# Layer prologues: modulation matmuls that wait for their weights alone, issued earlier in TensorE's stream

### Which function is being tuned?

```python
def adaln(x, e, w, b):                      # layer 0, three times
    gamma, beta = split(e @ w.T + b, 2)
    return ln(x) * (1 + gamma) + beta
# layer 0: self-attention with rope, cross-attention, GELU feed-forward, each after adaln
# layer 1: routed experts
nx = ln(x) * ln_gamma + ln_beta
combined = concat([nx, attention(nx, ctx), broadcast(cond)])
probs = softmax(combined @ router_W + router_b)
h = silu(combined @ e_w1 + e_b1)            # three experts
routed = sum((h @ e_w2 + e_b2) * probs)
g = sigmoid(silu(combined @ gate_w1 + gate_b1) @ gate_w2 + gate_b2)
x = x + g * (routed @ out_w + out_b)
# layer 2
shift_a, scale_a, gate_a, shift_m, scale_m, gate_m = split(silu(cond) @ W_mod + b_mod, 6)
# ... self-attention, cross-attention, GELU feed-forward; x += gate * branch
# layer 3: nine such rows from silu(cond) @ w_ada + b_ada;
# windowed self-attention, top-16 cross-attention, SwiGLU
```

### What does the change do?

The modulation weights get a semaphore of their own, `pw_loaded`; `loaded` then stands for the two bias loads alone. The modulation matmuls leave `prepare(L)` and become `modulations(L)`, which waits for `pw_loaded` only. For layers 1 and 3 they are issued inside the stream of the layer before, in the last slot before the last down matmuls (after the last up matmuls). For layers 0 and 2 they stand at the head of the layer. Layer 2's modulation weights ("third layer's") are loaded at the last batch's attention products of layer 1 in place of after its last `x`. VectorE waits for `loaded` after the statistics and the normalisation of the first batch and no longer ahead of them. Layer 2's gate rows, 512 columns a batch, alternate between banks `S[1]` and `S[2]`, so that two batches can be under way.

```diff
--- before.py
+++ after.py
@@ -245,7 +245,8 @@
         other = [0, 4, 0, 0, TILES]
         atts = [2, 0, 2, 1, 1]
         lns = [3, 1, 4, 1, 2]
-        loaded = prog("loaded", [0] * 5, [3] * 4 + [0], unit=16)
+        pw_loaded = prog("pw_loaded", [0] * 5, [1] * 4 + [0], unit=16)
+        loaded = prog("loaded", [0] * 5, [2] * 4 + [0], unit=16)
         w_loaded = prog("w_loaded", [0] * 5, [1] * 4 + [0], unit=16)
         w_rest = prog("w_rest", [0] * 5, [1] * 4 + [0], unit=16)
         first_in = sem("first_in")
@@ -434,6 +435,10 @@
 
             return [4, 6, 7, 8][b]
 
+        def gate_bank(L, b, g):
+
+            return S[1 + (b % 2 if L == 2 else g // 512)]
+
         def up_at(n):
 
             return 27 + (2 * n + 1) * 3 // 4
@@ -472,9 +477,10 @@
                 if L == 2:
 
                     sp.wait_ge(pv_done.handle, pv_done.at(1, B - 1, KC))
+                sp.dma_start(stk[:, 0:pw], ins[f"pw{L}"]).then_inc(pw_loaded.handle, 16)
+                if L == 2:
                     sp.dma_start(W[:, 0:first], ins["w2"][:, 0:first]).then_inc(w_loaded.handle, 16)
                     sp.wait_ge(x_done.handle, x_done.at(1, B - 1, 1))
-                sp.dma_start(stk[:, 0:pw], ins[f"pw{L}"]).then_inc(loaded.handle, 16)
                 if L in (1, 3):
                     sp.dma_start(W[:, 0:first], ins[f"w{L}"][:, 0:first]).then_inc(w_loaded.handle, 16)
 
@@ -674,7 +680,7 @@
                 if L == 0:
                     pool.wait_ge(ropeT_ready, 2)
                 if L >= 2:
-                    pool.wait_ge(loaded.handle, loaded.before(L, 3))
+                    pool.wait_ge(loaded.handle, loaded.before(L, 2))
                     pool.sem_inc(passed, 1)
                 step.reset()
                 if L in (0, 2):
@@ -1150,9 +1156,9 @@
         def _(pe):
             mm = pe.matmul
 
-            def prepare(L):
-
-                pe.wait_ge(loaded.handle, loaded.before(L, 3))
+            def modulations(L):
+
+                pe.wait_ge(pw_loaded.handle, pw_loaded.before(L, 1))
                 cols = MOD[L] * P + GATE[L]
                 c = condT if L < 2 else condS
                 for m in range(MOD[L]):
@@ -1160,15 +1166,23 @@
                         x = mm(S[0][:, m * B:(m + 1) * B], stk[:, k * cols + m * P:k * cols + (m + 1) * P], c[:, k, :],
                                start=k == 0, stop=k == KC - 1)
                 x.then_inc(prep_psum.handle, 1)
+
+            def prepare(L):
+
+                cols = MOD[L] * P + GATE[L]
                 if GATE[L]:
                     pe.wait_ge(condB_ready.handle, condB_ready.before(L, 1))
                 for b in range(B if GATE[L] else 0):
-                    pe.wait_ge(prep_read.handle, prep_read.before(L, b + 1))
+                    if L == 2:
+                        if b >= 2:
+                            pe.wait_ge(prep_read.handle, prep_read.before(L, b))
+                    else:
+                        pe.wait_ge(prep_read.handle, prep_read.before(L, b + 1))
                     lo = MOD[L] * P
                     for g in range(0, GATE[L], 512):
                         g1_ = min(g + 512, GATE[L])
                         for k in range(KC):
-                            x = mm(S[1 + g // 512][:, 0:g1_ - g], condB[:, k, b, :],
+                            x = mm(gate_bank(L, b, g)[:, 0:g1_ - g], condB[:, k, b, :],
                                    stk[:, k * cols + lo + g:k * cols + lo + g1_], start=k == 0, stop=k == KC - 1)
                     x.then_inc(prep_psum.handle, 1)
 
@@ -1180,6 +1194,7 @@
                     x.then_inc(ropeT_psum, 1)
                     pe.wait_ge(ropeT_ready, 2)
                 if L >= 2:
+                    pe.wait_ge(loaded.handle, loaded.before(L, 2))
                     for n, name in enumerate(("qkv", "qkv2")):
                         for i in range(4):
                             o = BCOLS[L][name] + i * P
@@ -1551,6 +1566,9 @@
                                 products(s - 1)
                             if 0 < u <= STEPS and u % NT == 0:
                                 max_rows(u // NT - 1)
+                            if u == STEPS + SPAN:
+                                pe.wait_ge(exp_ready.handle, exp_ready.before(L, G * STEPS))
+                                modulations(L + 1)
                             first_half(p, c)
                         else:
                             if c % NT == 2 and 0 <= (u - 10) // NT < GROUPS:
@@ -2063,6 +2081,8 @@
             pe.wait_ge(consts, 10)
             pe.wait_ge(cond_ready, 1)
             for L in range(LAYERS):
+                if L in (0, 2):
+                    modulations(L)
                 prepare(L)
                 if L:
                     ln_read(L - 1, B - 1, lns[L - 1])
@@ -2106,12 +2126,12 @@
                 dve.sem_inc(masks_ready, 1)
 
             def prepare(L):
-                dve.wait_ge(loaded.handle, loaded.before(L, 3))
                 if GATE[L]:
                     c = condT if L < 2 else condS
                     dve.tensor_copy(condB, c[:, :, :].rearrange("p k (b o) -> p k b o", o=1).to_broadcast([P, KC, B, P])).then_inc(condB_ready.handle, 1)
                 ln_stats(lambda t: x_all[:, t, :])
                 ln_apply(L, None, 1, lambda t: x_all[:, t, :])
+                dve.wait_ge(loaded.handle, loaded.before(L, 2))
                 dve.wait_ge(prep_psum.handle, prep_psum.before(L, 1))
                 step.did(dve.tensor_tensor(mod[:, 0:B, 0:MOD[L]], S[0][:, 0:MOD[L] * B].rearrange("p (m b) -> p b m", b=B),
                                            SV[:, 0:MOD[L]].rearrange("p (o m) -> p o m", o=1).to_broadcast([P, B, MOD[L]]), ALU.add))
@@ -2127,7 +2147,7 @@
                     bo = BCOLS[L]["gate"]
                     for g in range(0, GATE[L], 512):
                         hi = min(g + 512, GATE[L])
-                        x = dve.tensor_tensor(gates[:, b, g:hi], S[1 + g // 512][:, 0:hi - g], BB[:, bo + g:bo + hi], ALU.add)
+                        x = dve.tensor_tensor(gates[:, b, g:hi], gate_bank(L, b, g)[:, 0:hi - g], BB[:, bo + g:bo + hi], ALU.add)
                         if hi < GATE[L]:
                             step.did(x)
                             step.wait()
```

### Where does the old version spend its time?

How to read it: one execution, slowest core, us unless ns; L and a number is a source line. 1 busy time by engine, 2 the same in 40 slices (tenths; PEclk the granted TensorE clock), 3 DMA queues, 4 the chain that set the end, 5 groups by cost and what they waited for, 6 DMA issues and landing times.

```text
span 3621.6 us, 44752 instructions
## 1 busy us (share of the span) xinstructions
PE 3248.5 (90%) x16744; PEld 1639.6 (45%) x16744; DVE 1963.8 (54%) x4360; ACT 1560.4 (43%) x2634; POOL 615.7 (17%) x548
## 2 busy tenths in 40 slices
PE   7999898998899999799989899777779999999996
PEld 3344444333555555434444443355545544444444
DVE  3666454662112311356645466213448997988982
ACT  2555444553212211155544455313336676665662
POOL 2000000000000000000000000001014446464464
PEclk8999999998799999799999999878779999987898
DMA  2000000000200000100000000020000000000000
GB/s 96 6 7 1 1 1 7 1 1 6 107 1 6 6 0 9 77 1 7 7 1 1 7 1 1 28 80 1 1 7 7 1 7 1 7 1 7 1 1 12
DMA packets 11431, 46.76 MB, mean 13 GB/s; under 512 B 1376, under 2 KB 5728, under 8 KB 9568
## 3 DMA queue, kind: packets, MB, share of 16 engines
q1 hardware_dynamic: 10656, 42.00, 3.1%
q0 software_dynamic: 576, 2.10, 0.2%
HBM read 42.00 MB, written 2.10 MB: 12 GB/s over the span
## 4 chain that ended last, share of the span: by engine, by line
PE 73%; DVE 10%; ACT 7%; POOL 5%; issue 4%; DMA 1%; another core or an unknown queue 1%; SPq 0%; POOLq 0%; DVEq 0%; ACTq 0%
PE S L1288 14%; PE O L1302 7%; PE A L2021 6%; PE S L1815 4%; PE A L1265 3%; PE T L2031 3%; ACT pT L762 2%; PE T L1822 2%; PE O L1827 2%; PE S L1265 2%; PE T L1396 2%; PE T L1386 2%; PE T L1342 2%; PE A L1342 2%; POOL pn L623 2%
## 5 line engine op out<-in xcount | busy, mean ns | idle before, releaser
L762 ACT ACTIVATE pT<-S 128x512 f32<-128x512 f32 x1024 | 558.3, 596 | 832.8 <-PE S L1288 831.2
L2219 DVE TENSOR_REDUCE negmax<-S 128x1 f32<-128x512 f32 x512 | 353.2, 690 | 638.3 <-PE A L1265 514.3
L623 POOL TENSOR_TENSOR pn<-probs 128x512 f32<-128x512 f32 x256 | 324.7, 1272 | 397.0 <-ACT probs L1028 388.2
L1288 PE MATMUL S<-W 32*128 32x512 f32 x1024 | 338.1, 651 | 39.9 <-ACT pT L762 38.9
L1288 PE MATMUL S<-stk 32*128 32x512 f32 x1024 | 335.9, 643 | 31.7 <-ACT pT L762 30.6
L2219 DVE TENSOR_REDUCE negmax<-A 128x1 f32<-128x512 f32 x512 | 348.5, 681 | 2.8 <-PE A L1265 2.8
L1265 PE MATMUL S<-stk 32*128 32x512 f32 x512 | 299.0, 664 | 6.8 <-DVE negmax L2219 6.0
L1265 PE MATMUL A<-stk 32*128 32x512 f32 x512 | 300.7, 668 | 0.0
L1265 PE MATMUL S<-W 32*128 32x512 f32 x512 | 288.6, 643 | 0.6 <-DVE negmax L2219 0.5
L1265 PE MATMUL A<-W 32*128 32x512 f32 x512 | 288.8, 644 | 0.0
L1035 ACT ACTIVATE pT<-T 128x512 f32<-128x512 f32 x256 | 153.0, 598 | 155.5 <-PE T L1822 153.0
(11 more groups left out here) (390 smaller groups left out, 5851.3 us busy)
## 6 DMA issues: line engine op xcount, KB each, us to landing
W<-in_w SPq DMA_DIRECT2D x4, 2048.0 KB, 13.0
cx<-in_ctxT SPq DMA_DIRECT2D x12, 512.0 KB, 3.7
W<-in_w SPq DMA_DIRECT2D x1, 4358.0 KB, 14.5
W<-in_w SPq DMA_DIRECT2D x1, 3328.0 KB, 16.4
stk<-in_pw SPq DMA_DIRECT2D x2, 1536.0 KB, 6.5
W<-in_w SPq DMA_DIRECT2D x1, 3072.0 KB, 14.8
stk<-in_pw SPq DMA_DIRECT2D x1, 2304.0 KB, 9.3
x_all<-in_x SPq DMA_DIRECT2D x4, 512.0 KB, 14.0
```

Of the source, the lines that this page charges most:

```text
L623: pool.tensor_tensor(pn[:, i % 3, :], probs[:, i % 2, :], probs2[:, i % 2, :], ALU.subtract).then_inc(pn_ready.handle, 1)
L762: act.activation(hT[:, i % 8, :], S[i % 2][:, :], ACT.Exp, scale=QSC).then_inc(exp_ready.handle, 1)
L1288: mm(S[i % 2][:, :], k[rows(r), g, t * P:(t + 1) * P], q[rows(r), g, :], start=True, stop=True).then_inc(second_psum.handle, 1)
L2219: dve.tensor_reduce(negmax[:, gg % 2, t, row:row + 1], F[i % 2][:, :], AX.X, ALU.max, negate=True).then_inc(max_ready.handle, 1)
```

### How fast was the old version?

| | before |
|---|---|
| time, median of 3 runs | 3630.96 us (3627.01 to 3631.43) |
| the profiled execution's own time | 3623.45 us |
| its span in the trace | 3621.6 us |
| mean granted TensorE clock | 0.921 of full speed |
| TensorE matmul busy | 3248.5 us (90%) |
| VectorE, ScalarE, GpSimd busy | 1963.8, 1560.4, 615.7 us |
| share of the chain that ended last: TensorE, VectorE, ScalarE, GpSimd | 73%, 10%, 7%, 5% |

### What was expected?

At the layer boundaries nothing overlaps: TensorE waits for the bias load, then runs modulations on the path that sets the end. Removed 33 us, added 6, net 27 us less: 3604 us, range 3593 to 3613.

### Faster or slower?

Change in run time: -0.88%.

The changed kernel takes 3598.51 us (3596.82 to 3599.04) beside 3630.85 us of the kernel before (median of four runs, 3627.01 to 3631.43): ratio 0.9912, 95% interval 0.9895 to 0.993, about 32 us or 0.9% less, well clear of the noise. Timed a second time it gave 0.9907 (0.989 to 0.9924). The profiled executions took 3623.45 us before, which is 7 us under the median of its kernel, and 3596.82 us after; so their spans differ by only 26.6 us.

The account below looks back on a forecast made before the run.

Parts of the forecast that it names:

- Layer 1, "up to 12.1 us, of which 9 count": Boundary ahead of layer 1: up to 12.1 us of modulations removed, 9 counted because the context tile lands behind busy DMA.
- Layer 3, "about 10 us": Boundary ahead of layer 3: about 10 us removed, with the modulation matmuls moved off the path.
- Layer 2, "13 us": Boundary ahead of layer 2: 7.0 us of matmuls, 3 of load wait and 3 by two gate banks removed, 13 us.
- The charge of 6 us for putting the modulations into the slot under the GELU: Slots ending layers 0 and 2: modulations almost fit at full clock, otherwise stick out 6.4 and 4.7 us; 6 us added.
- the route to a slower end: Four-column matmuls drop the slot's clock, stick out 11 us; all later down matmuls at half clock, over 20 us; chance 0.02.
- Start, "about 1 us": Start of the kernel, ahead of layer 0's first product: about 1 us removed.
- The statistics fit under the load wait: Layer boundaries: VectorE's statistics fit under the modulation matmuls before the change and under the load wait after; no size given.

### Why the prediction held, and which terms were off

The main cause of the measured gain is the wait. Before the change, TensorE's modulation matmuls waited for three loads of which they use one, and the other two (biases) are issued only when the layer before has finished; so 12.1, 7.0 and 10.4 us of matmuls came after the load wait and not under it. Two further kernels show it, which keep all the rest of the change but have every layer's modulations at the head of the layer. Waiting for their weights alone, this kernel took 3590.67 us; with the wait for the biases put back and nothing else changed it took 3623.40 us, 32.7 us more. The stretches from the last up matmuls of layers 0 and 2 to the first product of the layer behind, here called the boundaries of layers 1 and 3, were 40.7 and 57.1 us in the first, and 49.4 and 67.8 us in the second, as long as before the change (49.3 and 67.4).

Freeing the wait is not all of it. With VectorE's wait put back ahead of its statistics the changed kernel took 3609.44 us, and with layer 2's modulation weights loaded late again 3606.14 us; the four boundaries together grew by 9.7 and 9.5 us of the 33.8 that the change took from them. So each of these two is needed for some 10 us of what the freed wait gives; without the freed wait all the other parts of the change together took 5.9 us from the boundaries.

- *The time.* Forecast was 27 us less, 3604 us with a range of 3593 to 3613; measured were 32 us less, 3598.51 us. Two terms were off by 3 to 4 us each (layer 2 and the slot, below), both so that the gain was forecast too small.
- *Layer 1, "up to 12.1 us, of which 9 count".* From the end of layer 0 (the issue of the bias load) to the first product of layer 1 it was 25.2 us before and 16.7 after: 8.5 us. The limit named, the context tile behind the weight transfer, is what the boundary ends on now (3.79 us idle on it).
- *Layer 3, "about 10 us".* From the end of layer 2 to the first product of layer 3: 41.3 us before, 31.0 after: 10.3 us.
- *Layer 2, "13 us".* Mis-sized. Its prologue, from the last transposes of layer 1 to the first product of layer 2, lost 16.4 us: 7.0 of matmuls as forecast, 1.8 of load wait where 3 were estimated, and 7.6 between `mod` (the row in which VectorE adds the biases) and the transposes (15.0 to 7.4 us) where the two gate banks were given 3. The estimate counted only alternation; it missed that, with no wait on `mod`, the first two batches' gate products also go under the load wait. In the kernel whose modulations wait for the biases, where no product could start early, `mod` to transposes took 11.0 us: about 4 us are the banks and the freed wait behind the load, and about 3.6 the start under it. This split is read from traces; no run has the banks alone. Loading layer 2's modulation weights late gave 10.0 us of this boundary back.
- *The charge of 6 us for putting the modulations into the slot under the GELU.* Too high. From the last up matmuls to the end of the layer the slot added 2.2 us at layer 0 and 0.1 at layer 2. The argument behind it held: the slot starts at full clock, so the matmuls took 6.88 and 5.56 us at a mean clock of 0.92 and 0.96, against 12.1 and 10.4 at 0.50, and stuck out little. Of the route to a slower end, the first step came late and the last not at all: the clock fell to 0.50 some 5 us after the modulations began and came back 6.8 us later, so only the first down group of layer 0 slowed, 5.14 to 6.49 us; the three later groups kept 3.62 us.
- *Start, "about 1 us".* 0.95 us.
- *What was left out.* Whether the slot is needed at all. At the head of the layer, under its own wait, the same work gave 3588.67 us where the slot gave 3593.76 on the same chip, since about 7 and 9 us pass between the last down matmul and the moment at which `mod` can start (last residual addition, statistics, load wait), and they cover it just as well.
- *"The statistics fit under the load wait".* Right at layers 2 and 3, where `mod` still waits 2.54 and 1.58 us for the biases; at layer 1 the statistics end 0.8 us after the biases land, and the wait for the context tile hides it. They have to be there: with VectorE's wait put back ahead of them the three boundaries grew by 9.9 us. Before the change the same order cost nothing, because 7 to 12 us of matmuls covered the 5.3 us of statistics.
- *Net.* 8.5 + 10.3 + 16.4 + 1.0 - 2.3 = 33.9 us off the boundaries, where 27 were forecast. The stretches between the boundaries, for which the forecast had no term, were 7.2 us longer in the profiled trace after the change than in the one before, hence 26.6 us between the spans; that this comes so near the forecast is luck, two misses of about 7 us that cancel. The medians give 32.

The Trainium skill, "DMA: Bandwidth & Descriptors", section "Rules for kernel authors", says to issue a transfer early, compute, and wait on its semaphore late. This case agrees, and adds that in this program a semaphore shared by an early and a late transfer made every reader wait for the late one: that cost about 10 us at layer 3 alone.

### What carries over to other kernels?

When several loads share one semaphore, ask for each reader which of them it uses; an early load that shares its count with a late one is no longer early. Give it a count of its own first, and only then look for a better place for the work: here 32.7 us hung on the wait, and the place in the busy stream cost about 5. What has been hidden under the work that moves (here 5.3 us of statistics) has to move too, or it becomes the new path; and the load itself has to be early (here 10.0 us at one boundary).

### What did the runs show of the hardware?

Matmuls of four columns took as long here as their weight loads (TensorE's load rows are busy for 12.02 of the 12.11 us that 56 of them took before the change), and that followed the clock: they start 112 ns apart at a granted clock of 1.00, behind dense matmuls, and 213 ns apart at 0.50, after 5.6 us of idle time; in that second case the clock stayed at 0.50 for all of the 12 us although TensorE was busy without a break. The Trainium skill, "TensorE: Matmul & The Clock Gate", section "LDWEIGHTS (loading the stationary operand)", puts a weight load at its columns divided by 1.2, in ns, which for 128 columns is an estimate of 107 ns. The rows at full clock come within 5% of it, and those at the lower level (1.2 GHz) show twice that.

So the same small matmuls are cheaper right behind dense work than behind a wait, 7.66 against 10.4 us for 48 of them.

And the clock's low stretches are partly a property of the program. Layer 1's loop, whose instructions did not change, took 490.61, 490.62 and 490.60 us in three traces of kernels with the slot (488.61 in the fourth, where VectorE waits ahead of its statistics), 485.66 and 485.57 in the two with the modulations at the head, and 487.7 in each of the two whose modulations wait for all loads. The longer it took, the longer the lower level was granted in it: 46 us in the first three, 41 in the fourth, 35 at the head, 40 with all waits. A change of a few microseconds ahead of such a loop can come back in it with either sign; here 2.9 us were lost against the kernel before, or 2.1 won. Layer 0's stream, in contrast, which no edit touches, varied from 895.4 to 899.7 us over the traces, and by 3.5 us between two traces of one kernel.
